# A graph network on one core: TensorE multiplies zeros while it waits in the preparation

## The edit

TensorE gets four loops of fixed length. Each round is eight matmuls of a 128 x 128 bf16 tile of zeros by itself into a bank that nothing else uses then. The first loop, of 18 rounds, stands behind the wait for the constants and ahead of the wait for the first tables; the second, of 14, ahead of the wait for the scans; the third, of 16, ahead of the wait for the counted tables; the fourth, of 7, ahead of the wait for the end of the preparation.

```diff
+            def keep_running(rounds):
+
+                with pe.Fori(0, rounds):
+                    for k in range(8):
+                        pe.matmul(ps[:, 7, 0:P], zeros[:, :], zeros[:, :], start=True, stop=True,
+                                  skip_group_check=True)
+
             pe.wait_ge(s_const, 10)
+            keep_running(18)
             pe.wait_ge(s_prep, PREP_ROWS)
 
             def transpose_rows_of(a, from_):
@@
                     m = pe.matmul(ps[0:1, 4 + a, c * P:(c + 1) * P], stat[:, a, c:c + 1], ident[:, :],
                                   start=True, stop=True, skip_group_check=True)
                 m.then_inc(s_prep_pe, 1)
+            keep_running(14)
             pe.wait_ge(s_prep, PREP_SCAN)
             for k in range(2):
                 m = pe.matmul(ps[:, k, 0:ET], ones_row[0:1, :], scan[0:1, k, 0:ET], start=True, stop=True)
             m.then_inc(s_prep_pe, 1)
 
+            keep_running(16)
             pe.wait_ge(s_prep, PREP_STEPS - 3)
             for k, (t, nb) in enumerate(((14, 0), (14, 1), (15, 0), (15, 1), (18, 0), (18, 1))):
                 m = pe.matmul(ps[0:1, 2 + k // 4, k % 4 * P:(k % 4 + 1) * P], tab_f[:, t, nb:nb + 1], ident[:, :],
                               start=True, stop=True, skip_group_check=True)
             m.then_inc(s_prep_pe, 1)
+            keep_running(7)
             pe.wait_ge(s_prep, PREP_STEPS)
```

## What the kernel has to compute

```python
edge_index = jnp.stack([src, dst])
h = jnp.maximum(_layernorm(x, axis=-1), 0.0)
x = x + _L0_gnn_ref(h, edge_index, ...)         # mean over neighbours, two layers
h = jnp.maximum(_layernorm(x, axis=-1), 0.0)
x = x + _L1_gnn_ref(h, edge_weight, ..., src, dst)   # weighted sum
h = jnp.maximum(_layernorm(x, axis=-1), 0.0)
x = x + _L2_gnn_ref(h, edge_attr_64, src, dst, ...)  # edge features, MLP
h = jnp.maximum(_layernorm(x, axis=-1), 0.0)
x = x + _L3_gnn_ref(h, ..., src, dst)           # top-32 of each row
```

## The kernel as it stood

| what | value |
|---|---|
| time, median of 3 runs | 1707.92 us (1705.35 to 1708.77) |
| profiled execution | 1709.9 us, span 1708.1 us |
| TensorE busy (matmul) | 1587.9 us, 93% of the span |
| VectorE busy | 960.3 us, 56% |
| mean granted TensorE clock | 0.971 |
| granted clock, 10 to 20 us | 1.00, TensorE busy 3.76 us of 10 |
| granted clock, 20 to 30 us | 0.82, busy 2.49 |
| granted clock, 30 to 40 us | 0.50, busy 2.14 |
| granted clock, 40 to 50 us | 0.50, busy 4.56 |
| granted clock, 50 to 60 us | 0.81, busy 9.01 |
| granted clock, 60 to 70 us | 1.00, busy 9.96 |

### Profiler output for the unedited kernel

The page is one execution under the profiler, slowest core; times in us unless marked ns, Lnnn a source line. Parts: engine busy times, 40 slices in busy tenths (PEclk is TensorE's granted clock), DMA queues, the critical chain, the costliest instruction groups (busy, mean ns, idle before and its releaser), DMA issues.

```text
span 1708.1 us, 41810 instructions
## 1 busy us (share of the span) xinstructions
PE 1587.9 (93%) x11011; PEld 1227.7 (72%) x11012; DVE 960.3 (56%) x2841; ACT 625.3 (37%) x1718; POOL 326.2 (19%) x926
## 2 busy tenths in 40 slices
PE   2899999999988999899999999999899999977996
PEld 1555565555666777588878888888778888855885
DVE  5788888888842222233336666666537777773111
ACT  6677787777721111111112222222234444430000
POOL 1565565655610000000000000000011111110000
PEclk8899999999999999999999999999999999988998
DMA  4266676757696666333355655566322212211444
GB/s 133 70 179 170 156 193 164 186 155 195 163 255 202 193 193 194 127 120 130 122 161 155 178 160 159 163 179 174 108 82 80 76 64 80 80 39 62 150 153 152
DMA packets 353541, 245.55 MB, mean 144 GB/s; under 512 B 195243, under 2 KB 337383, under 8 KB 353511
## 3 DMA queue, kind: packets, MB, share of 16 engines
q1 hardware_dynamic: 353510, 245.19, 50.1%
HBM read 138.17 MB, written 99.31 MB: 139 GB/s over the span
## 4 chain that ended last, share of the span: by engine, by line
issue 60%; PE 33%; DVE 3%; POOL 2%; DVEq 1%; SPq 0%; POOLq 0%; DMA 0%; ACT 0%
PE ps L1377 21%; PE ps L1466 8%; POOL work L643 2%; PE ps L1420 1%; PE ps L1418 1%; DVE e_buf L997 0%; DVE work L943 0%; PE ps L1412 0%; PE ps L1639 0%; SPq L419 0%; PE ps L1353 0%; DVE small L1253 0%; PE ps L1365 0%; DVE e_buf L1013 0%; PE ps L1370 0%
## 5 line engine op out<-in xcount | busy, mean ns | idle before, releaser
L1466 PE MATMUL ps<-arena 128*128 128x256 f16 (+1 forms) x5000 | 605.3, 274 | 18.3 <-DVE arena L1317 8.9
L1466 PEld LDWEIGHTS ps<-arena 128*128 128x128 f16 x5000 | 488.1, 98 | 115.5 <-issue 47.2
L1377 PE MATMUL ps<-e_buf 128*128 128x400 bf16 (+1 forms) x2476 | 374.8, 308 | 23.6 <-DVE e_buf L997 23.5
L1377 PEld LDWEIGHTS ps<-e_buf 128*128 128x128 bf16 x2476 | 217.6, 98 | 169.6 <-DVE e_buf L997 51.6
L1460 PE MATMUL ps<-arena 128*128 128x256 f32 x1250 | 279.6, 381 | 0.6 <-ACT arena L791 0.6
L1460 PEld LDWEIGHTS ps<-arena 128*128 128x128 f32 x1250 | 236.5, 191 | 32.3 <-ACT arena L791 0.9
L628 POOL TENSOR_SCALAR e_buf<-e_buf,w_col 128x128 bf16<-128x128 bf16 x600 | 220.9, 382 | 162.5 <-DVE e_buf L993 156.1
L643 POOL TENSOR_TENSOR work<-work 128x256 f32<-128x256 f32 x75 | 54.4, 726 | 1000.7 <-ACT work L836 1000.7
L997 DVE TENSOR_SCALAR e_buf<-iota,off_g,front 128x400 bf16<-128x400 f16 (+1 forms) x619 | 222.3, 405 | 35.0 <-PE ps L1377 30.6
L993 DVE TENSOR_SCALAR e_buf<-iota,front 128x128 bf16<-128x128 f16 x419 | 111.4, 273 | 40.5 <-PE ps L1377 26.8
L669 ACT ACTIVATE e_buf<-e_buf,front 128x128 bf16<-128x128 bf16 x219 | 88.3, 403 | 106.8 <-DVE e_buf L993 106.4
(11 more groups left out here) (214 smaller groups left out, 1580.4 us busy)
## 6 DMA issues: line engine op xcount, KB each, us to landing
arena<-turned_blocks SPq DMA_DIRECT2D x75, 800.0 KB, 4.3
wgt_blocks<-arena SPq DMA_DIRECT2D x25, 1600.0 KB, 10.3
arena<-wgt_blocks SPq DMA_DIRECT2D x25, 1600.0 KB, 8.3
cnt_blocks<-work SPq DMA_DIRECT2D x25, 800.0 KB, 5.6
turned_blocks<-arena SPq DMA_DIRECT2D x25, 800.0 KB, 3.5
e_raw<-edge_features_padded SPq DMA_DIRECT2D x25, 576.0 KB, 7.8
edge_features_padded<-in_edge_attr SPq DMA_DIRECT2D x24, 512.0 KB, 9.9
out<-arena SPq DMA_DIRECT2D x24, 128.0 KB
```

What stands on the lines that cost most here:

```text
L1377: return pe.matmul(bank[:, 0:wide], rows_, cols, start=start, stop=True, skip_group_check=True)
L1466: m = pe.matmul(agg[par][:, 0:wide], BLK16[par][:, b * P:(b + 1) * P], ZH[zin(i)][:, b * ZW + part * D:b * ZW + part * D + wide], start=(b ...
```

## Measured

Run time stayed within half a per cent, down by 0.35%.

The changed kernel takes 1702.03 us (median of 12 runs, 1699.13 to 1703.68), the kernel before, run beside it, 1706.84 (1704.41 to 1710.82). The ratio is 0.9965, with a 95% interval of 0.9956 to 0.9974, so 0.26% to 0.44% faster. On the 1707 us of before that is 4.4 to 7.5 us, with 6.0 for the ratio itself; the two medians differ by 4.8. The profiled execution has a span of 1700.8 us against 1708.1, and a mean granted clock of 0.977 against 0.971.

The account below looks back on a forecast made before the run. The path alternates between VectorE and TensorE, with TensorE the bound from the build's start. Four gains sum to 6.4 us; less 1.4 leaves 5 us gained: 1703.0 us, from 1700.0 to 1710.5.

Parts of the forecast that it names:

- The four terms of the sum: Gains in TensorE's short preparation stages and at the build's start if zeros hold the clock up: 1.7, 1.4, 1.3, 2.0; 6.4 us.
- transposes: Sixteen TensorE transposes of L1353 in the preparation: claimed to fall from 3.58 to 1.9 us, 1.7 us less.
- spreading of the scans: TensorE stage L1365 in the preparation: claimed to fall from 2.97 to 1.6 us, a gain of 1.4 us.
- turning of the tables: TensorE stage L1370 in the preparation: claimed to fall from 2.72 to 1.45 us, a gain of 1.3 us.
- first 28 products: 28 matmuls at 49.00, start of the build: claimed to take 4.5 us instead of 6.56, a gain of 2.0 us.
- all on the path: Claim that the whole 6.4 us shortens the kernel, as the build behind the preparation is TensorE's.
- The length of the loops: Zero matmuls estimated at 65 ns, 0.6 us a round with branch; 18, 14 and 16 rounds just fit their waits, 7 don't.
- The step that missed: 1.4 us taken off the gain for loop length, with the first product after the last loop waiting about 1 us longer.
- The strongest way to the other side: Rounds stay at 0.8 us: 55 take 44 us where waits hold 31; 13 lost against 6.4 gained, 1714; slower 0.18.

## Afterwards

### Why the prediction was right, and the step that missed

**The outcome and its cause.** The forecast was 1703.0 us, 5 us faster; the time is 1702.03, and the ratio 0.9965 is worth 6.0 us of 1707. Its interval, 4.4 to 7.5 us, holds the 5 us of the forecast and also the 6.4 us before its deduction, so the time alone does not say which was right; the traces do, below. The cause is TensorE's rate in four short places of the preparation, held up by the multiplied zeros. With the same loops around register additions in place of the matmuls the kernel took 1708.96 us beside 1708.83 before, ratio 1.0004, and the stages had their old durations; with the matmuls they are short. By the traces the loops by themselves give 0.10 us, in an earlier start of the transposes; what matters is that the array works.

**The four terms of the sum** were the gains of four TensorE stages that ran slowly. Three were sized from one ratio, that of the slow group of sixteen transposes to the fast group of sixteen matmuls behind it (3.58 and 1.91 us), and the fourth from the pace of the 32 products behind the first 28.

| stage | forecast gain | measured |
|---|---|---|
| transposes | 1.7 | 3.58 - 1.97 = 1.61 |
| spreading of the scans | 1.4 | 2.97 - 1.57 = 1.40 |
| turning of the tables | 1.3 | 2.72 - 1.47 = 1.25 |
| first 28 products | 2.0 | 6.56 - 4.46 = 2.10 |
| sum | 6.4 | 6.36 |

The lead in the trace is 6.60 us at tile 0 of the build; the other 0.25 is there already as the transposes begin, at 15.99 instead of 16.24, of which 0.15 is the edge list's landing (VectorE starts at 8.37 instead of 8.52) and 0.10 is TensorE's start behind the tables (0.04 us instead of 0.14, and 0.04 with the register additions too). The Trainium skill, in "TensorE: Matmul & The Clock Gate", Part 1 ("What's actually happening"), says that the throttled state is the default and that activity lifts it; the trace agrees, with 3.58 us for sixteen transposes after idle time and 1.97 for the same sixteen after zeros.

**That it is all on the path** held. Ahead of the build VectorE and TensorE take turns, so a microsecond off a TensorE stage moves VectorE's next step by a microsecond; in the build TensorE is the bound. The lead of 6.60 us at tile 0 is 6.47 at tile 24, and the span ends 7.3 us sooner. The last 0.8 us came in later stages, and no run tells whether they are more than the scatter of executions.

**The length of the loops.** The estimate of 65 ns a matmul of zeros was somewhat high: 112 of them took 6.43 us with their branches, 57 ns each. The Trainium skill, in "TensorE: Matmul & The Clock Gate" under "Wait — 56ns, not 53.3ns?", gives 55.6 ns for 128 columns at the fast level, and the trace agrees: 56.6 (12.68 us / 224, branches in it, in the kernel with twice the rounds). The first two loops ended 1.05 and 1.16 us ahead of the tables that they bridge. For the first that is not sure in every execution: its start is slow for a time that varies, and in the run without the fourth loop it took 10.89 us instead of 9.69 and ended as the tables were ready, with nothing to spare and nothing lost. The third left nothing: its 8.95 us, part of it at the slow level, ended as VectorE did. In the run without the fourth loop it took 7.32 us, TensorE then waited 1.59 us for VectorE, and the step from the spreading to the tables was the same 10.4 us in both, so it cost nothing.

**The step that missed** is the deduction of 1.4 us. About 1 us of it stood for the fourth loop, which was held to make the first product wait, on the path; the rest, for the other loops, did not show either, as none of the three delayed its stage. The delay behind the fourth loop is there: before, the first product began 0.06 us after its one-hots were made (47.61 to 47.67), and now 0.69 (43.11 to 43.80), 0.63 us more. It comes about as forecast: the loop ended at 42.45, and 1.35 us went by before the first product, as long as VectorE took to load its steps. But it isn't on the path. VectorE's one-hots for the first products and for the group of 28, before (first two rows) and after:

```profile
47.28 0.33 DVE L997 TENSOR_SCALAR e_buf<-iota,off_g,front 128x200 bf16<-128x200 f16 x1 [1.81 <-issue]
48.46 1.07 DVE L997 TENSOR_SCALAR e_buf<-iota,off_g,front 128x400 bf16<-128x400 f16 x3
42.78 0.33 DVE L997 TENSOR_SCALAR e_buf<-iota,off_g,front 128x200 bf16<-128x200 f16 x1 [1.80 <-issue]
43.96 1.07 DVE L997 TENSOR_SCALAR e_buf<-iota,off_g,front 128x400 bf16<-128x400 f16 x3
```

The first four products are followed by a wait for VectorE's next one-hots, and the group of 28 begins 4.49 us earlier than before, behind the wider one-hots (48.46 and 43.96), as VectorE's own lead of 4.50 has it (40.66 against 45.16 at the end of the preparation). With the fourth loop left out the first four products began 0.45 us sooner and the 28 did not, but these took 6.09 us instead of 4.46. The loop that was charged for a delay earns 1.6 us. Without the wrong deduction the forecast would have been 6.4 us of gain, against 6.6 in the trace at tile 0 and 6.0 by the ratio. That 1703.0 came within 1 us of the measured time all the same is in part luck: 1.4 us is less than the width of the interval.

**The strongest way to the other side**, rounds of 0.8 us that overrun the waits and lose more than the stages gain, did not come about, but its mechanism is real: with twice the rounds in all loops the kernel took 1720.34 us in its one execution, and tile 0 of the build came 19.9 us later. The price per round was what was wrong in it, 0.453 us and not 0.8. A price of 0.8 is that of the slow level: from 29 to 32 us, at 0.50, the changed kernel's trace has at most 31 matmuls of zeros, so at least 0.77 us for eight.

### What to carry to other kernels

Where TensorE and another engine take turns in short stages, look at like instructions after idle time and right behind other work (here 3.58 and 1.91 us for sixteen): the ratio tells what such a stage would gain from filler matmuls, and a good part of the worth can lie in the first work of the next phase (here 2.10 us of 6.36). Fill the wait for most of its length with work that ends before the operand comes, since a round past it costs its full 0.45 us, leave room for a slow start of the filler itself (the first loop took 9.69 to 10.89 us in three traces), and check the end of a filler against the next wait that really binds: here the first products had 0.63 us to give.

### What the runs showed of the hardware that was not expected

- The granted clock in the records does not show the slow rate at the start. In the kernel before it reads 1.00 from 16.2 us on, while the sixteen transposes take 224 ns each, against 123 ns for the same sixteen in the changed kernel:

```profile
17.20:18.20 1.00, 1.00 (x7) 1.00 (x6) 1.00 1.09 346
18.20:19.20 1.00, 1.00 (x6) 1.00 (x6) 1.00 1.10 347
```

  (the columns are the stretch, its length, TensorE busy and its instructions, weight loads, clock, and DMA share and GB/s; an instruction that crosses a border counts on both sides). The Trainium skill, in "TensorE: Matmul & The Clock Gate" under "Seeing it yourself", warns that the clock's trace events are not to be fully trusted; this case agrees, and the instruction's own duration is the surer witness. How soon this hidden slow rate ends is not the same in each execution: of the zeros of the first loop, which begin at 5.3 us, the stretches of one microsecond have twelve or thirteen up to 8 us in the changed kernel and up to 11 us in the run without the fourth loop, and twenty-one or twenty-two from 9 and from 11 us on. By that the first loop took 9.69 us in the one and 10.89 in the other.
- The clock fell to 0.50 from 29 to 32 us in the changed kernel, in the third loop of zeros, behind 1.16 us of idle time and 1.57 us of spreading from one row. In the run without the fourth loop, whose program is the same up to there, with 1.15 and 1.58 us, it stayed at 1.00, and the same 128 matmuls took 7.32 instead of 8.95 us. Zeros do not hold the clock in every execution.
- How soon the clock rose in the build was not the same either: 4.8 us after the group of 28 began in the kernel before, 4.6 with the register additions, 3.8 without the fourth loop, 2.6 with the first loop alone.
